# Decoder layer with top-2 experts: another order of work in the routed stage, and the down weights of each tile by DMA

### What is the reference?

```python
# x: (16, 100, 128); 8 experts, hidden size 512, each token goes to its top 2
x = _layernorm(x + attention(x))                 # linear attention over the own tokens
x = _layernorm(x + cross_attention(x, ctx_1024)) # 1444 context rows in each batch
logits = flat_x @ Wr
top_vals, top_idx = jax.lax.top_k(logits, 2)
rw = jax.nn.softmax(top_vals, axis=-1)
combine = jnp.sum(rw[..., None] * jax.nn.one_hot(top_idx, 8), axis=1)
g = jnp.einsum('nc,ech->neh', flat_x, Wg)
u = jnp.einsum('nc,ech->neh', flat_x, Wu)
h = jax.nn.silu(g) * u
eo = jnp.einsum('neh,ehc->nec', h, Wd) * DEPTH_SCALE
out = jnp.einsum('ne,nec->nc', combine, eo)
x = _layernorm(x + out)
```

### What was edited?

The list of each engine in the routed stage is put in another order, and some work changes engine:

- In the last but one phase GpSimd makes the low rows, splits the last expert's weights and starts two scatters ahead of the subtraction of the maxima (`place_max`), not behind it.
- The down weights of a tile come by a DMA from SBUF to SBUF on SyncE's queue (`load_down`); VectorE copies gate and up alone, one tile ahead, not two.
- VectorE makes the low part of the hidden values for tiles 16 to 19 and 29 to 38, GpSimd for the others.
- The second group's 8 scatters are issued at tiles 16 to 19, two a tile (before: at tiles 14 to 21, one a tile); the ranking of the second group is cut into pieces at more tiles.
- The first group's 24 gathers are issued in one run after tile 28 (before: two a tile among the low parts).
- At the end VectorE takes mean and variance itself (`bn_aggr`), GpSimd raises to the power -1/2 once a group, and the second group is added batch by batch as its gathers land.

```diff
     HS = 4
-    XS = 4
+    XS = 6
     LAG = 2
...
     RESIDENT = E - 2
+    PIECES = EARLY + B - SPLIT
     VW = DH + 1
...
-    PE_AT = {0: "Y", 3: "G", 5: "O", 8: "X", 10: "L", 13: "P"}
-    ACT_AT = {3: "G", 8: "X", 9: "B", 11: "E"}
-    DVE_AT = {0: "Y", 5: "O", 7: "N", 10: "L", 12: "R", 13: "P"}
-    POOL_AT = {0: "Y", 6: "N", 9: "B"}
-    SCATTER_FROM = 14
+    PE_AT = {0: "Y", 2: "G", 3: "O", 7: "X", 9: "L", 13: "P"}
+    ACT_AT = {2: "G", 7: "X", 8: "B", 11: "E"}
+    DVE_AT = {0: "Y", 3: "O", 6: "N", 9: "L", 10: "R", 11: "S", 13: "P", 14: "Q", 15: "U", 21: "W", 22: "V"}
+    POOL_AT = {0: "Y", 4: "N", 9: "B"}
+    SCATTER_FROM = 16
+    SCATTER_TO = SCATTER_FROM + SIZES[1]
     GATHER_FROM = SLOTS[0] + LAG + 1
+
+    def low_by_vector(i):
+
+        return SCATTER_FROM <= i < SCATTER_TO or GATHER_FROM <= i < NT - 1
+
+    def low_count(by_vector, i):
+
+        return sum(low_by_vector(j) == by_vector for j in range(i + 1))
...
         G = sb("G", [N, B, 2, D], stack=late)
+        MV = sb("MV", [N, B, 2], stack=late)
+        RSTD = sb("RSTD", [N, B], stack=late)
         late.close()
...
         wst_in, w_split, w_copied = sem("wst_in"), sem("w_split"), sem("w_copied")
+        w_in = [sem(f"w_in{i}") for i in range(HS)]
         xt_in = [sem(f"xt_in{i}") for i in range(XS)]
         rows_turned, rows_split = sem("rows_turned"), sem("rows_split")
-        gate_filled, up_filled, silu_done, h_done, hhi_done, hlo_done, d_done, eo_copied = (
-            sem(n) for n in ("gate_filled", "up_filled", "silu_done", "h_done", "hhi_done", "hlo_done", "d_done", "eo_copied"))
+        gate_filled, up_filled, silu_done, h_done, hhi_done, hlo_done, hlo_made, d_done, eo_copied = (
+            sem(n) for n in ("gate_filled", "up_filled", "silu_done", "h_done", "hhi_done", "hlo_done", "hlo_made", "d_done", "eo_copied"))
         eo_stored = [sem(f"eo_stored{i}") for i in range(HS)]
-        gathered = [sem(f"gathered{k}") for k in range(TB)]
-        y_done, stored = sem("y_done"), sem("stored")
+        gathered = [sem(f"gathered{k}") for k in range(PIECES)]
+        var_done, rstd_done, y_done, stored = (sem(n) for n in ("var_done", "rstd_done", "y_done", "stored"))
...
+            def load_down(i):
+
+                if i == 0:
+                    sp.wait_ge(w_split, 3 * E)
+                    sp.wait_ge(qs_done, B)
+                if i == HS - 1:
+                    sp.wait_ge(pv_done, KT * B)
+                if i >= HS:
+                    sp.wait_ge(d_done, i - HS + 1)
+                e = sp.value_load(expert_of[0:1, i:i + 1], min_val=0, max_val=E - 1)
+                sp.dma_start(wcur[i % HS][:, :, 2, :],
+                             W_all[:, bass.ds(e, 1), :, 2, :].rearrange("p o a h -> p (o a) h")).then_inc(w_in[i % HS], 16)
+
...
             sp.wait_ge(scored, STEPS * (B - 1))
-            for i in range(XS + LAG):
+            for i in range(XS):
                 load_rows(i)
+            load_down(0)
             for i in range(NT + LAG):
-                if i + XS + LAG < NT:
-                    load_rows(i + XS + LAG)
+                if XS <= i + XS - 1 < NT:
+                    load_rows(i + XS - 1)
+                if i + 1 < NT:
+                    load_down(i + 1)
                 if i >= LAG:
...
                                              in_offset=bass.IndirectOffsetOnAxis(ap=slot[:, c, b:b + 1], axis=0))\
-                  .then_inc(gathered[b // BPB], 16)
+                  .then_inc(gathered[EARLY + b - SPLIT if g else b // BPB], 16)
...
                     norm_context(later(batch, 3))
+                if here == B - 2:
+                    for k in range(EARLY):
+                        low_rows(k)
+                    split_weights(staged(batch))
+                    pool.wait_ge(rows_lo, EARLY)
+                    pool.wait_ge(rows_zeroed, 32)
+                    pool.wait_ge(placed, 1)
+                    scatter(0, 0, 0)
+                    scatter(0, 0, 1)
                 if "B" in has:
                     place_max(later(batch, 1))
-                if staged(batch) is not None:
+                if staged(batch) is not None and here != B - 2:
                     split_weights(staged(batch))
...
                 if here == B - 2:
-                    for k in range(EARLY):
-                        low_rows(k)
-                    pool.wait_ge(rows_lo, EARLY)
-                    pool.wait_ge(rows_zeroed, 32)
-                    pool.wait_ge(placed, 1)
-                    for b in range(SPLIT // 3):
+                    for b in range(1, SPLIT // 2):
                         for c in range(2):
...
                 if here == B - 1:
-                    for b in range(SPLIT // 3, SPLIT):
+                    for b in range(SPLIT // 2, SPLIT):
                         for c in range(2):
...
-            routed = [(b, c) for b in range(SPLIT, B) for c in range(2)]
-            back = [(b, c) for b in range(SPLIT) for c in range(2)]
-            for i in range(NT):
-                low_hidden(i)
+            def last_power(g):
+
+                pool.wait_ge(var_done, g + 1)
+                blk = BLOCKS[g]
+                nc.gpsimd.tensor_tensor(RSTD[:, blk], RSTD[:, blk], minushalf[0:N, blk], ALU.pow).then_inc(rstd_done, 1)
+
+            for i in range(SLOTS[0] + LAG + 1):
+                if not low_by_vector(i):
+                    low_hidden(i)
                 if POOL_AT.get(i) == "Y":
...
                     low_rows(EARLY)
-                k = i - SCATTER_FROM
-                if k == 0:
+                if i == SCATTER_FROM:
                     pool.wait_ge(rows_lo, TB)
                     pool.wait_ge(placed, 2)
-                if 0 <= k < len(routed):
-                    scatter(1, *routed[k])
-                k = i - GATHER_FROM
-                if k == 0:
-                    for j in range(HS):
-                        pool.wait_ge(eo_stored[j], 16 * len(range(j, SLOTS[0], HS)))
-                if 0 <= k:
-                    for b, c in back[2 * k:2 * k + 2]:
-                        gather(0, b, c)
-            for b, c in back[2 * (NT - GATHER_FROM):]:
-                gather(0, b, c)
+                if SCATTER_FROM <= i < SCATTER_TO:
+                    for c in range(2):
+                        scatter(1, SPLIT + i - SCATTER_FROM, c)
+            for j in range(HS):
+                pool.wait_ge(eo_stored[j], 16 * len(range(j, SLOTS[0], HS)))
+            for b in range(SPLIT):
+                for c in range(2):
+                    gather(0, b, c)
+            low_hidden(NT - 1)
             for j in range(HS):
                 pool.wait_ge(eo_stored[j], 16 * len(range(j, NT, HS)))
-            for b, c in routed:
-                gather(1, b, c)
-            for k in range(TB):
-                token_moments(3 + 2 * TB + k, block_at(k))
+            for b in range(SPLIT, B):
+                for c in range(2):
+                    gather(1, b, c)
+                if b == SPLIT + 1:
+                    last_power(0)
+            last_power(1)
...
-            def rank_experts(g, src, reader):
+            def copy_logits(g, src, reader):
...
+
+            def compare_experts(g):
+
+                blk, n = BLOCKS[g], SIZES[g]
                 shape = [N, n, E, E]
...
                   .then_inc(logits_less_max, 1)
-                nc.vector.tensor_tensor(tied, tied, before[:, :, :].unsqueeze(1).to_broadcast(shape), ALU.mult)
+
+            def count_experts(g):
+
+                blk, n = BLOCKS[g], SIZES[g]
+                larger, tied = RK[0][:, 0:n, :, :], RK[1][:, 0:n, :, :]
+                nc.vector.tensor_tensor(tied, tied, before[:, :, :].unsqueeze(1).to_broadcast([N, n, E, E]), ALU.mult)
                 dve.drain()
...
                 nc.vector.reciprocal(rsm[:, 2, blk], rsm[:, 1, blk])
+                dve.drain()
+                nc.vector.tensor_scalar(rsm[:, 1, blk], rsm[:, 2, blk], DEPTH_SCALE, None, ALU.mult)
+                dve.drain()
+
+            def routing_shares(g):
+
+                blk, n = BLOCKS[g], SIZES[g]
                 for c in range(2):
...
                 dve.drain()
-                nc.vector.tensor_scalar(rsm[:, 1, blk], rsm[:, 2, blk], DEPTH_SCALE, None, ALU.mult)
                 for c in range(2):
...
-            def place_rows(g, src, reader):
+            def count_tiles(g, src):
...
+
+            def place_rows(g, src, reader):
+
+                blk, n, tiles = BLOCKS[g], SIZES[g], SLOTS[g]
                 nc.vector.tensor_tensor(behind[:, :, :], before[:, :, :], repeat(tiles_of[:, :], N, E), ALU.mult)
...
                   .then_inc(reader, 1)
+                dve.drain()
+
+            def list_rows(g):
+
+                blk, n, tiles = BLOCKS[g], SIZES[g], SLOTS[g]
                 shape = [1, tiles, E - 1]
...
                         nc.vector.memset(SEL[:, :, :], 0.0)
-                        rank_experts(0, wk, w_read)
+                        copy_logits(0, wk, w_read)
```

(93 more changed lines are left out.)

### Where does the old version spend its time?

How to read it: one execution, slowest core, us unless ns; L and a number is a source line. 1 busy time by engine, 2 the same in 40 slices (tenths; PEclk the granted TensorE clock), 3 DMA queues, 4 the chain that set the end, 5 groups by cost and what they waited for, 6 DMA issues and landing times.

```text
span 945.7 us, 22545 instructions
## 1 busy us (share of the span) xinstructions
PE 726.6 (77%) x8175; PEld 416.4 (44%) x8175; DVE 651.3 (69%) x1394; ACT 540.1 (57%) x904; POOL 577.5 (61%) x756
## 2 busy tenths in 40 slices
PE   6676477898889898888889889889878647778610
PEld 3564233444444444444444444434434247768510
DVE  5659867678778778778787787786863136787434
ACT  3230302678778778778778778778636635556300
POOL 5777812266576776776774574676305746386885
PEclk9756657799999999999999999999967979799955
DMA  5100055316416245355465236243220111112111
GB/s 143 32 0 2 35 94 109 70 40 106 88 25 127 93 71 121 93 76 117 88 162 111 59 54 105 61 59 80 82 33 4 36 47 41 35 51 72 43 41 39
DMA packets 48926, 64.92 MB, mean 69 GB/s; under 512 B 7266, under 2 KB 33218, under 8 KB 48834
## 3 DMA queue, kind: packets, MB, share of 16 engines
q1 hardware_dynamic: 45762, 60.33, 30.2%
q0 software_dynamic: 3072, 3.30, 1.4%
HBM read 43.24 MB, written 20.35 MB: 67 GB/s over the span
## 4 chain that ended last, share of the span: by engine, by line
PE 45%; DVE 19%; POOL 15%; issue 10%; POOLq 3%; DVEq 3%; ACT 2%; DMA 1%; SPq 1%; ACTq 0%
PE PS L1614 14%; PE PS L1581 11%; DVE mxs L1322 11%; PE PS L1406 4%; POOL G L779 4%; PE PS L1597 4%; POOL rows_dram L773 3%; POOL hlo L832 3%; PE PS L1407 2%; PE PS L1408 2%; PE PS L1444 2%; PE PS L1503 1%; DVE X L1124 1%; POOL tsm L595 1%; DVEq L1325 1%
## 5 line engine op out<-in xcount | busy, mean ns | idle before, releaser
L1322 DVE TENSOR_REDUCE mxs<-PS 128x1 f32<-128x481 f32 (+1 forms) x624 | 382.2, 651 | 127.7 <-PE PS L1581 118.3
L960 ACT ACTIVATE pr<-PS 128x800 f32<-128x800 f32 (+1 forms) x384 | 310.4, 837 | 114.2 <-PE PS L1597 112.1
L1581 PE MATMUL PS<-khi,qbd 64*128 64x481 f16 (+1 forms) x576 | 193.0, 387 | 69.8 <-DVE mxs L1322 65.9
L1614 PE MATMUL PS<-pr,vs 128*18 128x200 f32 x3072 | 172.4, 343 | 0.3 <-ACT pr L960 0.3
L1597 PE MATMUL PS<-qs,ks 57*128 57x200 f16 x1536 | 166.1, 254 | 2.3 <-ACT pr L960 2.2
L1581 PEld LDWEIGHTS PS<-khi,qbd 64*128 64x128 f16 x576 | 52.3, 94 | 171.9 <-DVE mxs L1322 131.8
L698 POOL TENSOR_TENSOR klo<-exact,khi 128x361 f16<-128x361 f32 x64 | 55.9, 875 | 91.4 <-ACT exact L889 91.4
L689 POOL TENSOR_TENSOR xlo<-exact,xhi 128x512 f16<-128x512 f32 (+1 forms) x48 | 52.7, 1100 | 91.7 <-ACT exact L881 91.7
L1614 PEld LDWEIGHTS PS<-pr,vs 128*18 128x18 f32 x3072 | 72.1, 98 | 58.7 <-issue 28.1
L1597 PEld LDWEIGHTS PS<-qs,ks 57*128 57x128 f16 x1536 | 68.9, 96 | 52.3 <-issue 31.5
L832 POOL TENSOR_TENSOR hlo<-hh,hhi 128x512 f16<-128x512 f32 x40 | 50.6, 1266 | 42.5 <-ACT hhi L1008 42.0
(11 more groups left out here) (232 smaller groups left out, 1492.7 us busy)
## 6 DMA issues: line engine op xcount, KB each, us to landing
ks<-k_dram SPq DMA_DIRECT2D x192, 90.2 KB
ct<-in_ctx SPq DMA_DIRECT2D x16, 704.0 KB
k_dram<-khi SPq DMA_DIRECT2D x16, 361.0 KB, 3.2
k_dram<-klo SPq DMA_DIRECT2D x16, 361.0 KB, 4.3
xt<-rows_dram SPq DMA_DIRECT2D x40, 64.0 KB, 1.9
eo_dram<-eo SPq DMA_DIRECT2D x40, 64.0 KB, 1.7
wst<-in_L_ffn_Wg SPq DMA_DIRECT2D x8, 256.0 KB, 2.7
wst<-in_L_ffn_Wu SPq DMA_DIRECT2D x8, 256.0 KB, 3.0
```

The costliest lines, as they stand in the source:

```text
L960: nc.scalar.activation(pr[u % 4][0:w, :, :, :].rearrange("p g h q -> p g (h q)"), score[h][0:w], ACT.Exp, scale=SCALE).then_inc(exp_done, 1)
L1322: nc.vector.reduce_max(mxs[s][:, tile, c:c + 1], mxp[unit_slot(s, unit)][:, 0:CHW[c]], AXL.X)\
L1581: nc.tensor.matmul(dst, rows, khi[s][half, keys], start=True, stop=True).then_inc(mx_filled, 1)
L1614: last = nc.tensor.matmul(pvp[32 * c:32 * c + 2 * VW, 2 * N * h:2 * N * (h + 1)], vs[s][:, place:place + 2, :].rearrange("p g i -> p (g i) ...
```

### How fast was the old version?

| | before |
|---|---|
| median of 3 executions | 947.47 us |
| profiled execution | 947.47 us |
| its span | 945.7 us |
| PE, DVE, ACT, POOL busy | 77%, 69%, 57%, 61% |
| low part of the hidden values, POOL, 40 times | 50.6 us, mean 1266 ns |
| copy of a tile's weights, DVE, 40 times | 55.5 us, mean 1390 ns |
| mean DMA traffic | 69 GB/s |

### What happened to the run time?

Run time went down by 3.3%.

The changed kernel takes 915.71 us (median of 4, 914.9 to 916.97) against 947.61 us for the kernel before on the same chip: ratio 0.9667, 95% interval 0.965 to 0.9684, 31.9 us less. The forecast was 903 us, 889 to 922.

The account below looks back on a forecast made before the run. The prediction held that GpSimd's list mostly sets the pace in the routed stage; savings of 12, 11, 9 and 12 us sum to 44 us, giving 903 us, in a range of 889 to 922.

Parts of the forecast that it names:

- the four places: Routed stage: ahead of the tiles, tiles of the first group, last 12 tiles, the end; 44 us saved in sum.
- The first three terms: Savings forecast ahead of the tiles (12 us), in the first group's tiles (11 us) and in the last 12 tiles (9 us).
- Ahead of the tiles: Before the first rows: weight split, low rows and two scatters move into GpSimd's idle time, 12 us off the path.
- The tiles of the first group: From 767 to 866 us: VectorE takes four low parts, its copy shrinks by a third, ranking is spread; 11 us saved.
- The slower outcome that the prediction named: Down-weight transfers queue ahead of row loads and stores, down products wait; 40 tiles lose 64 us, about 967 us; chance 0.04.
- The gathers: Last 12 tiles: ten low parts leave GpSimd, gathers beside VectorE's copies may grow longer; 9 us saved.
- The end: From last gather's issue to last norm: batches added as landed, VectorE makes moments, one power on path; 12 us saved.

### Why was the prediction right, and what each term missed?

**The main cause.** The kernel became 31.9 us faster (947.61 to 915.71) mainly because work was moved in, or taken out of, GpSimd's instruction list where that list sets the pace. Work ahead of the scatters moved into time in which GpSimd stood idle: undone alone in the changed kernel, this cost 7 us. The low parts left the run of gathers: undone alone, 6.4 us. Four rounds of moments and norms behind the last gather became one: put alone into the kernel before, this saved 9 us. With the same order but all weights still copied by VectorE, the kernel took 921.31 us: the order gives some 26 of the 32 us, the DMA of down weights about 5, net of the late stores that it causes. The new order within the first group's tiles was not undone alone; its share is what the other parts leave.

**The direction and the four places held; the sum was too high by 12 us.** The prediction said 903 us and added 12, 11, 9 and 12 us to 44. By the timelines the four stretches gave 7.5, 6.5, 5.5 and 12.9, which is 32.5, less 1.8 for an attention that ended later in this profile. The first three terms counted what leaves GpSimd's list and not all of what the move costs elsewhere.

**Ahead of the tiles: 12 forecast, 7.5 found.** The forecast took low rows, weight split and two scatters as free once they lie in GpSimd's idle time. The move itself gave 11.0 us: from GpSimd's step on the maxima to the last scatter pass 33.7 us, not 44.7. But the maxima came 3.5 us later, counted from the ranking (23.8 for 20.3 us). The idle time was GpSimd's own only: VectorE ranked the first group's experts just then, and most of its steps with two inputs in SBUF grew, from 0.96 to 1.75 us for an addition and from 0.26 to 1.05 for a small subtraction, while the reduction beside them stayed at 0.95. With the split held back until the ranking had ended, the steps went back, the ranking took 2.9 us less and the first tile began 2.8 us earlier, counted from the ranking; that experiment shows the cause of 2.9 of the 3.5 us. The Trainium skill, "SBUF — State Buffer", section "Who interferes with whom", states that a VectorE instruction with two SBUF inputs contends with a GpSimd one that reads SBUF, and that a reduction never does; both sides of that agree with these rows, though the first long two-input step kept its 0.95 us while GpSimd's cast beside it took 1.35 for 0.61. With the old list put back in the changed kernel the time rose to 923.87 us, 7 us by the ratios.

**The tiles of the first group: 11 forecast, 6.5 found.** The forecast counted on fewer low parts for GpSimd, a shorter copy for VectorE and a spread ranking. Up to VectorE's product of the hidden values of tile 27 the tiles went 8.8 us faster (83.2 for 92.0 us from the first row product), and the first gather now stands behind the low part of tile 28, not of tile 29, which is one tile of 2.1 us less. When GpSimd was through with that low part it could have issued the first gather 10.5 us earlier than before, near the estimate. Then 4.0 us were given back: GpSimd waited 4.2 us, not 0.2, because the store of the group's last result was issued 3.7 us after the result was there and landed after another 3.7 us. The forecast weighed the new traffic against the DMA engines and found room, rightly: by its own figures 156 GB/s would take 58% of them, and they were at 0.60 at most in the stretches read, at 181 GB/s. It did not weigh it against SyncE, whose list for one tile holds a row load of 0.45 us, the read of the expert's number and the wait ahead of it of 0.9, the down weights of 0.64 and the store of 0.61, 2.7 us together with the gaps, against 2.04 us for most tiles there. When the expert's number was not read (expert 0's down weights for every tile, so the results are wrong), the store went out 0.02 us after its result and the first gather came 4.8 us earlier, counted from the first product. With the down weights copied by VectorE again, that store went out at once, but the product of tile 27 came 6.3 us later than in the changed kernel; so up to 6.3 of the 8.8 us hang on the shorter copy, and part of these may be the clock (0.91 granted there, not 0.96).

**The slower outcome that the prediction named** had the transfers ahead of the stores, which exists, and every down product waiting for its weights, which hardly exists: SyncE issues a tile's down weights ahead of the store of the third tile before it, and TensorE waited only 1.8 us for them up to the first gather. It costs some 5 us in one place and not 64.

**The gathers: 9 forecast, 5.5 found.** The forecast let ten low parts leave this run. Ten did leave GpSimd, those of tiles 29 to 38, but that of tile 29 had stood ahead of the first gather, so nine left this stretch, 10.5 us of work. The 32 gathers were busy for 33.6 us in all, not 35.8; with all weights copied by VectorE they took 36.2, so the shorter copies do that. Two things were not in the term. The last tile's low part now comes behind all 24 gathers of the first group, so that its down product, copy and store lie bare: GpSimd waits 4.3 us for that store, where four gathers lay behind that low part before and covered it. And the power over twelve columns, 2.3 us and not 1.04, lies among the second group's gathers. From 55.0 us, 10.5 and 2.2 go, and 2.3 of power and 4.9 more of idle time come: 49.5, and 49.4 were measured. With the low parts and gathers interleaved again the kernel took 921.91 us, 6.4 more by the ratios, so GpSimd does set the pace there.

**The end: 12 forecast, 12.9 found.** From the last gather's issue to the end of the last norm 7.9 us pass where 20.9 did. This was the best term, since every step of it was read from the timeline and nothing else runs at the end that could be disturbed. What it owed, the first group's power, was paid in the stretch ahead: with the new end alone in the kernel before, that stretch grew by 2.9 us, so the end was worth 10 us net.

**What stays open.** Why a store takes 3.7 us to land was not separated: the down weights share its queue and the DMA engines, and no kernel had them on another queue. In the changed kernel itself the last tile's store, with no down weights left to bring, landed in 1.5 us. How much of the tile loop's gain is the order, the shorter copy or the granted clock was not measured apart either.

### What carries over to other kernels?

Idle time on one engine is free only if the engine that works beside it doesn't slow down: before work is moved into a gap, look at what the neighbour does in it, and whether the gap's end hangs on that neighbour. Count a new DMA in the issuing engine's time for each tile, the read of a register from memory with it, and not only in bytes; when the queue's list is longer than the tile, what it issues last arrives late. And where steps are taken out of a list, ask what they had covered: here four gathers had covered the wait for the last store.

### What did the runs show of the hardware?

- A weight split on GpSimd and a ranking on VectorE slow each other: the split's subtraction up to 1.68 for 1.16 us and its cast up to 1.35 for 0.61, VectorE's two-input step 1.75 for 0.96 and a selection of 96 columns 0.73 for 0.21; a reduction kept its 0.95.
- A DMA of 256 KB from SBUF to SBUF with the expert's number in a register took SyncE 0.64 us to issue and some 0.9 us for the read and the wait ahead of it; with a fixed number the issue was 0.61 and the rest was gone.
- A store of 64 KB from SBUF to DRAM landed in 3.71 us while down weights were being moved, and in 1.52 us in the same kernel when none were left.
- GpSimd's power -1/2 took 1.04 us for four columns and 2.32 for twelve.
